# Self and latent attention of layer 0: from loops over four-tile slots in fp32 to an unrolled one-tile pipeline in three fp32r passes

**Trace summary.** How to read it: one execution, slowest core, us unless ns; L and a number is a source line. 1 busy time by engine, 2 the same in 40 slices (tenths; PEclk the granted TensorE clock), 3 DMA queues, 4 the chain that set the end, 5 groups by cost and what they waited for, 6 DMA issues and landing times. The chain is left out here.

```text
span 2011.1 us, 38810 instructions
## 1 busy us (share of the span) xinstructions
PE 1794.6 (89%) x14828; PEld 1334.5 (66%) x14829; DVE 942.5 (47%) x1496; ACT 618.0 (31%) x1294; POOL 505.9 (25%) x394
## 2 busy tenths in 40 slices
PE   7999999999967787769999986678599999999997
PEld 5777777777634444457888852335488888888885
DVE  2444444444424535455646403635807483866810
ACT  2433333333211010015555531112133333333332
POOL 1111111111000001005656530000134443443432
PEclk9999999999978887759999987979699999999998
DMA  7211111010030000045556726450716364654612
GB/s 242 84 43 32 42 42 42 31 42 31 2 118 3 3 22 2 13 147 161 169 167 170 239 68 245 175 188 21 239 38 193 102 192 117 197 170 136 198 21 58
DMA packets 112037, 211.45 MB, mean 105 GB/s; under 512 B 8680, under 2 KB 29288, under 8 KB 111920
## 3 DMA queue, kind: packets, MB, share of 16 engines
q1 hardware_dynamic: 101648, 186.10, 27.3%
q0 software_dynamic: 10304, 24.12, 6.4%
HBM read 188.89 MB, written 23.40 MB: 106 GB/s over the span
## 5 line engine op out<-in xcount | busy, mean ns | idle before, releaser
L1368 POOL TENSOR_TENSOR x_hl<-rows,x_hh 128x512 fp32r<-128x512 f32 x138 | 193.1, 1399 | 262.0 <-ACT x_hh L1412 261.2
L1492 PE MATMUL x_YP<-x_w2l,x_hh 128*128 128x512 f32 x552 | 229.2, 415 | 5.5 <-DVE x_w2l L1321 4.9
L1470 PE MATMUL x_HP<-x_w1l,x_xh 128*128 128x512 f32 x552 | 221.5, 401 | 3.9 <-ACT x_xh L1391 2.4
L1493 PE MATMUL x_YP<-x_w2h,x_hh 128*128 128x512 f32 x552 | 217.9, 395 | 0.0
L1471 PE MATMUL x_HP<-x_w1h,x_xh 128*128 128x512 f32 x552 | 217.4, 394 | 0.0
L1319 DVE CAST x_w1h<-x_stage 128x1024 fp32r<-128x1024 f32 x96 | 107.5, 1120 | 227.7 <-PE x_HP L1475 226.0
L1397 ACT ACTIVATE rows<-x_HP 128x512 f32<-128x512 f32 x138 | 82.5, 598 | 371.4 <-PE x_HP L1475 371.3
L308 POOL TENSOR_TENSOR c_ctxl<-c_raw,c_ctxh 128x1024 fp32r<-128x1024 f32 x30 | 71.1, 2372 | 389.3 <-ACT c_ctxh L464 389.3
L1475 PE MATMUL x_HP<-x_w1h,x_xl 128*128 128x512 f32 x552 | 149.8, 393 | 0.0
L1496 PE MATMUL x_YP<-x_w2h,x_hl 128*128 128x512 f32 x552 | 149.5, 393 | 0.0
L1321 DVE TENSOR_TENSOR x_w1l<-x_stage,x_w1h 128x1024 fp32r<-128x1024 f32 x96 | 126.8, 1321 | 7.2
(11 more groups left out here) (269 smaller groups left out, 3153.6 us busy)
## 6 DMA issues: line engine op xcount, KB each, us to landing
x_stage<-in_w SPq DMA_DIRECT2D x192, 512.0 KB, 4.1
l_ctxT<-in_ctxT SPq DMA_DIRECT2D x32, 516.0 KB, 8.8
c_raw<-in_ctxT SPq DMA_DIRECT2D x32, 512.0 KB, 3.7
l_ctxn<-in_ctx SPq DMA_DIRECT2D x32, 512.0 KB, 7.1
c_maskt<-in_mask SPq DMA_DIRECT2D x8, 514.0 KB, 4.3
rows_out<-rows SPq DMA_DIRECT2D x16, 256.0 KB, 2.3
sums<-x SPq DMA_DIRECT2D x2, 2048.0 KB, 12.6
s_wqkv<-in_wqkv SPq DMA_DIRECT2D x1, 3072.0 KB, 10.2
```

The costliest lines, as they stand in the source:

```text
L1368: pool.tensor_tensor(hl[:, 4 * c:4 * c + 4, :].rearrange("p k n -> p (k n)"), g[c % 2], hh[:, 4 * c:4 * c + 4, :].rearrange("p k n -> p (k ...
L1470: pe.matmul(HP[:, c % 2, :], xh[:, k, :], w1l[:, k, cols], start=(k == 0), stop=False)
L1492: pe.matmul(YP[:, 0, :], hh[:, k, :], w2l[:, k, :], start=(k == 0), stop=False)
L1493: pe.matmul(YP[:, 0, :], hh[:, k, :], w2h[:, k, :], start=False, stop=False)
```

**Old kernel.**

| | us |
|---|---|
| median of three runs | 2014.82 (2012.39 to 2015.34) |
| the profiled execution's own time | 2012.89 |
| its span in the trace | 2011.1 |
| TensorE busy over the span | 1794.6 (89%) |
| VectorE, ScalarE, GpSimd busy | 942.5, 618.0, 505.9 |
| `phase_self0`: load of `s_wqkv` issued | 572.47 |
| next phase's first load issued | 877.09 |

**Task.**

```python
# self attention, 16 heads of 32, causal over 32 tokens
qkv = x_normed @ qkv_weights                        # (1024, 512) @ (512, 1536)
a = softmax(mask(q @ k.T / sqrt(32)))
x = x + heads(a @ v)
# latent attention of the feed-forward part, 16 heads of 16, no mask
hs = ln(x)
Q = hs @ q_w + q_b; K = hs @ k_w + k_b; V = hs @ v_w + v_b    # K, V: 256 wide
attn = softmax(Q[..., :16] @ K.T / sqrt(16))
mla_out = concat(attn @ V, 0) @ o_w + o_b
probs = softmax(mla_out @ router_w + router_b)      # 8 experts, top 2, go to the mixture
```

**Modification.** The loop over slots is gone. All engines walk one unrolled list of periods -1 to 8, one tile further in each period: in period j tile j is projected and scored, tile j-1 has its self attention summed and its latent projections and scores made, tile j-2 its latent sums and output, tiles j-3 and j-4 their router transposes and logits. Projections are made in three fp32r passes of high and low parts (x high by w low, x high by w high, x low by w high); the weights are split on ScalarE and VectorE (some on GpSimd), the transposed rows on ScalarE and VectorE. The 64 products of 32x32 of a stage stand together, for one tile, between two projections. Five PSUM banks are shared out by a fixed order; scores have two, sums one. The loads of the weights come in pieces. The core of the diff:

```diff
-        wqkv = sb("wqkv", [P, K, 3 * D])
-        latw = sb("latw", [P, K, LC])
...
+        raw = {c: sb("raw" + c, [P, DEEP[c], WIDE[c]]) for c in CHUNKS}
+        high = {c: sb("high" + c, [P, DEEP[c], WIDE[c]], F32R) for c in CHUNKS}
+        low = {c: sb("low" + c, [P, DEEP[c], WIDE[c]], F32R) for c in CHUNKS}
...
-        R = [ctx.enter_context(nc.psum_tensor(f"s0_R{s}", [P, 512], F32)) for s in range(SL)]
-        AT = ctx.enter_context(nc.psum_tensor("s0_AT", [P, SL, 512], F32))
+        R = ctx.enter_context(nc.psum_tensor("s0_R", [P, 5, 512], F32))
+        SC = [ctx.enter_context(nc.psum_tensor(f"s0_SC{n}", [P, 512], F32)) for n in range(2)]
+        PV = ctx.enter_context(nc.psum_tensor("s0_PV", [P, 512], F32))
...
+            def low_x(n, t):
+                dve.wait_ge(xh_ready[n], t + 1)
+                dve.tensor_tensor(xl[n][:].rearrange("p k n -> p (k n)"), bank(f"XT{n}", t),
+                                  xh[n][:].rearrange("p k n -> p (k n)").bitcast(F32), ALU.subtract)\
+                   .then_inc(free[place[f"XT{n}", t][0]], 1)
...
-            with pe.Fori(0, T // SL) as it:
-                staggered([x_T(0, XT0), qkv, scores0, sum0, x_T(1, XT1), latent_qkv, scores1, sum1, out], GROUPS, it)
...
+            def project(name, t, i, x_high, x_low, low_ready):
+
+                deep, out = DEEP[name], bank(name, t)[:, 0:WIDE[name]]
...
+                if i < 2 * deep:
+                    op = pe.matmul(out, x_high[:, i // 2, :], (low, high)[i % 2][name][:, i // 2, :], start=(i == 0), stop=False)
+                else:
+                    op = pe.matmul(out, x_low[:, i - 2 * deep, :], high[name][:, i - 2 * deep, :], start=False, stop=(i == 3 * deep - 1))
...
+            for j in PERIODS:
+                if is_tile(j):
+                    for i in range(3 * K):
+                        self_project("Q", j, i)
+                if is_tile(j - 1):
+                    for h in range(H):
+                        sums(j - 1, h)
+                if is_tile(j):
+                    for i in range(3 * K):
+                        self_project("K", j, i)
+                if is_tile(j - 2):
+                    for h in range(H):
+                        latent_sums(j - 2, h)
+                if is_tile(j):
+                    for i in range(3 * K):
+                        self_project("V", j, i)
+                if is_tile(j - 1):
+                    x_T(1, j - 1)
+                if is_tile(j):
+                    for h in range(H):
+                        scores(j, h)
+                if is_tile(j - 1):
+                    for i in range(3 * K):
+                        latent_project("LQK", j - 1, i)
+                if is_tile(j - 2):
+                    latent_rows_T(j - 2)
+                if is_tile(j + 1):
+                    x_T(0, j + 1)
+                if is_tile(j - 1):
+                    for i in range(3 * K):
+                        latent_project("LV", j - 1, i)
+                if is_tile(j - 2):
+                    for i in range(6):
+                        out_project(j - 2, i)
+                if is_tile(j - 1):
+                    for h in range(H):
+                        latent_scores(j - 1, h)
...
```

More of the change, by code:

```diff
@@ L749, in phase_self0 @@
[L749 to L763, removed]
+        wide = lambda a, k: a.rearrange("p (k n) -> p k n", k=k)
@@ new lines, in phase_self0 @@
+        mhalf = sb("mhalf", [P, 1])
+        stats, mv, veps, rstd = ([sb(f"{a}{n}", [P, w]) for n in range(2)] for a, w in (("stats", 6), ("mv", 2), ("veps", 1), ("rstd", 1)))
+        xn = [sb(f"xn{n}", [P, D]) for n in range(2)]
+        xh, xl = ([sb(f"{a}{n}", [P, K, P], F32R) for n in range(2)] for a in ("xh", "xl"))
+        qT, kn, vn = sb("qT", [P, H, 32]), sb("kn", [P, D]), sb("vn", [P, D])
+        sm, pT = ([sb(f"{a}{n}", [P, H, S]) for n in range(2)] for a in ("sm", "pT"))
+        nm, rs, ri = ([sb(f"{a}{n}", [P, H]) for n in range(2)] for a in ("nm", "rs", "ri"))
@@ new lines, in phase_self0 @@
+        SC = [ctx.enter_context(nc.psum_tensor(f"s0_SC{n}", [P, 512], F32)) for n in range(2)]
+        PV = ctx.enter_context(nc.psum_tensor("s0_PV", [P, 512], F32))
+        PIECES = {c: K if c in "QKV" else 1 for c in CHUNKS}
+        chunk_in = {c: [sem(f"in{c}{i}") for i in range(PIECES[c])] for c in CHUNKS}
+        chunk_high, chunk_low = {c: sem("high" + c) for c in CHUNKS}, {c: sem("low" + c) for c in CHUNKS}
+        biases_in, mhalf_set, rows_stored = sem("biases_in"), sem("mhalf_set"), sem("rows_stored")
@@ new lines, in phase_self0 @@
+        var_ready, rstd_ready, xn_ready, xh_ready = ([sem(f"{a}{n}") for n in range(2)] for a in ("var_ready", "rstd_ready", "xn_ready", "xh_ready"))
+        made, free = ([sem(f"{a}{n}") for n in range(5)] for a in ("made", "free"))
+        sc_read = sem("sc_read")
+        sc_made, shifted, exp_done, pT_ready = (
+            [sem(f"{a}{n}") for n in range(2)] for a in ("sc_made", "shifted", "exp_done", "pT_ready"))
+        pv_made = [sem(f"pv_made{n}") for n in range(2)]
+        heads_read, ao_ready, aoh_ready, lqT_ready, rowsT_ready = (
+            sem(a) for a in ("heads_read", "ao_ready", "aoh_ready", "lqT_ready", "rowsT_ready"))
@@ new lines, in phase_self0 @@
+        x_added, lshift, lexp = sem("x_added"), sem("lshift"), sem("lexp")
+        BANK = {"Q": 0, "K": 1, "V": 2, "XT1": 3, "LQK": 4, "LV": 0, "AOT": 1, "XT0": 2, "OUT": 3, "LG": 1, "ROWST": 4}
+        ORDER = (("Q", 0), ("K", 0), ("V", 0), ("XT1", 1), ("LQK", 1), ("AOT", 2), ("XT0", -1), ("LV", 1), ("OUT", 2), ("LG", 4), ("ROWST", 3))
+        LAST_ORDERS = {T + 1: (("LG", 4), ("ROWST", 3), ("AOT", 2), ("LG", 3), ("OUT", 2)), T + 2: (("ROWST", 3), ("LG", 3))}
+        PERIODS = range(-1, T + 1)
@@ new lines, in phase_self0, with bank, wait_made, wait_read @@
+        place, counts = {}, [0] * 5
+        for j in range(-1, T + 3):
+            for name, lag in LAST_ORDERS.get(j, ORDER):
+                if 0 <= j - lag < T:
+                    counts[BANK[name]] += 1
+                    place[name, j - lag] = (BANK[name], counts[BANK[name]])
+        def bank(name, t):
+            return R[:, place[name, t][0], :]
+        def wait_made(eng, name, t):
+            eng.wait_ge(made[place[name, t][0]], place[name, t][1])
+        def wait_read(eng, name, t):
+            eng.wait_ge(free[place[name, t][0]], place[name, t][1])
@@ L783, in _ @@
             sp.wait_ge(rows_stored, 16 * T)
+        BIASES = 16 * 4
         @block.gpsimd
         def _(pool):
+            pool.memset(qpad[:], 0.0)
             pool.memset(mhalf[:], -0.5).then_inc(mhalf_set, 1)
             pool.wait_ge(mhalf_set, 1)
[L790 to L807, removed]
+            def rsqrt(n, t):
+                pool.wait_ge(var_ready[n], t + 1)
+                pool.tensor_tensor(rstd[n][:], veps[n][:], mhalf[:], ALU.pow).then_inc(rstd_ready[n], 1)
@@ new lines, in low_chunk @@
+            def low_chunk(c):
+                pool.wait_ge(chunk_high[c], 1)
+                pool.tensor_tensor(piece(low, c, 0), piece(raw, c, 0), piece(high, c, 0).bitcast(F32), ALU.subtract).then_inc(chunk_low[c], 1)
+            for j in PERIODS:
+                if is_tile(j - 1):
+                    rsqrt(1, j - 1)
+                    pool.wait_ge(xn_ready[1], j)
+                    pool.tensor_tensor(x[:, j - 1, :], x[:, j - 1, :], xn[1][:], ALU.add).then_inc(x_added, 1)
+                if is_tile(j + 1):
+                    rsqrt(0, j + 1)
+                if j == 0:
+                    for c in ("LQK", "LV", "OUT"):
+                        low_chunk(c)
@@ L809, in _ @@
         @block.vector
         def _(dve):
[L811 to L832, removed]
@@ L928, in _ @@
-            for s in range(SL):
-                last = dve.memset(qpad[s][:], 0.0)
-            last.then_inc(qpad_zero, 1)
-            for free in r_free + at_free:
-                dve.sem_inc(free, 1)
-            with dve.Fori(0, T // SL) as it:
-                staggered([norm0, q_T, softmax0, add_heads, None, latent_qkv, softmax1, latent_out, latent_biased], GROUPS, it)
-            router_vector(dve, core, lg, lmax, lsum, linv, AT[:, 0, :], rb, logits_made, lshift, lexp)
+            by_head = lambda a: a.rearrange("p (h k) -> p h k", h=H)
@@ new lines, in _, with variance, normed @@
+            flat = lambda a: a.rearrange("p h k -> p (h k)")
+            def variance(n, t):
+                dve.drain()
+                dve.bn_stats(stats[n][:], x[:, t, :])
+                dve.drain()
+                dve.bn_aggr(mv[n][:], stats[n][:])
+                dve.drain()
+                dve.tensor_scalar(veps[n][:], mv[n][:, 1:2], EPS, None, ALU.add).then_inc(var_ready[n], 1)
+            def normed(n, t):
+                dve.wait_ge(rstd_ready[n], t + 1)
+                if t > 0:
+                    wait_made(dve, f"XT{n}", t - 1)
+                    if n == 1:
+                        dve.wait_ge(x_added, t)
```

(336 more changed lines are left out.)

209 lines of the change are left out of this document (56 added, 153 removed).

**After the run.**

| | before | after |
|---|---|---|
| median, us | 2013.61 (2010.19 to 2015.34, 4 runs beside those of after) | 1933.6 (1931.56 to 1934.92, 4 runs) |
| span of the profiled execution | 2011.1 | 1933.1 |
| the phase, from its first load to the next phase's first | 304.6 | 223.6 |

The ratio is 0.96, 95% interval 0.9584 to 0.9615: 80 us less, all of it in the phase (81.0 us; what lies outside it differs by 3 us). The time lies in the range, at its lower end; the forecast gave 57 us of the 80.

A forecast was written before the change was run, and what follows sets the result against it. TensorE was taken to bound the rewritten phase: 202 us busy, 8 of issue gaps and 35 idle make about 245 instead of 305 us; of 60 us off, 3 were held back, giving 1957 us, range 1932 to 1986.

The forecast's parts named there:

- The bound: In the rewritten phase: TensorE bounds it, by its own work (236.8 of 305 us) and 68 us standing still.
- The issue gaps: In the phase's rows of 32x32 products: 43 us of issue gaps fall to 8, another 35 us less.
- The passes: In the phase's projections: fp32r passes replace fp32 products, about 158 us busy becomes perhaps 123, 35 us less.
- the 29 expected: Forecast for plain fp32 projections in the new pipeline: 26 us more at full clock, about 29 with half-clock stretches.
- Filling, draining and waits: In the phase's new pipeline: some 25 us idle at the ends, perhaps 10 us of waits in the periods.
- the 245 forecast: Length of the rewritten phase: 202 us busy, plus 8, plus 35 idle, about 245 us instead of 305.
- The other side: In the phase: gaps stay at 32 rows, VectorE's chain adds 5 us a tile; kernel about 2040 us; slower: 0.05.

**Why the prediction was right, and where its sum was not.**

**The main cause.** The phase became 81.0 us shorter because TensorE, which bounds it, now hardly stands still for want of instructions (37.4 us of such waits became 7.9), and so is also granted the higher clock for longer; the cheaper passes are the smaller part. One run had the new pipeline with plain fp32 products in place of the passes. Between the kernel before and that one, the records of TensorE are the same 4624, and the phase goes from 304.6 to 237.5 us: 47.0 us less idle time (67.8 to 20.8), 37.7 of them in what the profile puts down to issue (43.1 to 5.4), and 20.1 us less busy time (236.8 to 216.7) at a clock of 0.92 instead of 0.81. The passes then take off 13.9.

**The bound** was named rightly. In the steady part of the kernel after TensorE is busy for 25.00 us of a window of 25.00 (650 to 675 us), and VectorE for 18.

**The issue gaps** (of 43 us, 8 should stay). 7.9 us stayed. They went because the rows of small products no longer abut. Instructions come in packets of 16384 bytes, which are 128 small products with their weight loads. Such a row runs through in 1.2 us, and in a long row about 2.4 us more pass from the start of the next packet until TensorE goes on, so packets start some 3.4 to 3.7 us apart. Before, rows of 256 to 512 records came in one piece, and 18 of 20 gaps ended 1.25 to 1.60 us after a packet had landed (the other two, 5.7 us together, when VectorE had transposed the exponentials); now most rows of 128 stand behind a projection of nearly 3 us. With the same instructions reordered so that two rows meet twice a period, the issue gaps rose from 7.9 to 18.6 us and the phase by 19.7. With the old kernel's loop merely written out, they stayed at 43.7 us and the phase at 304.0. So it is the order, and not that the loop was written out. The Trainium skill, in "Runtime: NRT & Kernel Launch", section "Instruction fetch mechanics", says that instructions are refilled in blocks of 16 KiB, 256 instructions; by the size of the packets the trace agrees. It calls the cost of crossing a block "mostly hidden" and gives TensorE a store of 2048 instructions. That would be 1024 records with their loads; here a row stopped after 217, so on the cost of short products the measurement decides. It also advises unrolling against stalls at branches, which changed nothing here with two turns.

**The passes** (35 us less busy time, 237 down to 202). The total was nearly right, 198.5, but for another reason than was given, and so in part by luck. In the same pipeline the passes save 18.2 us of busy time (216.7 to 198.5). The other 20.1 us of the 38.3 came with unchanged products, from the clock. The time of the phase at half clock (1.2 instead of 2.4 GHz) fell from 117 us to 40 in the pipeline with plain products; TensorE was busy for 76 and 27 us of these, and half of the difference is 24 us, about what was measured. The prediction took the clock as something to be had in passing (114 us of passes "at full clock", 123 at the one granted), and not as what the gaps had cost.

**Why three cheaper passes gave 13.9 us and not the 29 expected of them by the sum of their lengths.** At full clock they are worth what was reckoned (26 us): taking half of the busy time at half clock off, TensorE's work is 216.7 - 13.6 = 203.1 us with plain products and 198.5 - 21.7 = 176.8 with passes, 26.3 less. 8 us of it go back to the clock (TensorE is busy at half clock for 43 us instead of 27) and 4.3 to idle time (25.1 instead of 20.8). Shorter projections bring the rows of small products closer together (22.6 us a tile instead of 24.6, medians) and have less time to cover a packet: between 590 and 760 us the issue gaps are 7.3 us against 0.8, in the whole phase 7.9 against 5.4. That the passes cause these gaps by their length fits, but was not isolated. One such gap of the kernel after, with its price: the scores stop after 102 records for 1.54 us, and right behind them the clock is half for 6.8 us (a pass of Q starts every 0.43 us instead of 0.23).

```profile
681.02 1.07 PE L1112 MATMUL s_SC<-s_lkT,s_lqT 32*32 32x32 f32 x102
683.63 0.43 PE L1112 MATMUL s_SC<-s_lkT,s_lqT 32*32 32x32 f32 x26 [1.54 <-issue]
...
687.56 0.63 PE L1087 MATMUL s_R<-s_highQ,s_xh 128*128 128x512 f32 x1
687.99 0.63 PE L1087 MATMUL s_R<-s_lowQ,s_xh 128*128 128x512 f32 x1
```

**Filling, draining and waits** (forecast: 25 us idle at the ends and 10 in the periods). This is the term that was mis-sized, and with 18 of the 21 us by which the phase came out shorter than the 245 forecast it is nearly the whole error. Apart from the issue gaps TensorE is idle for 17.2 us, not 35: 11.9 at the ends (up to 590 us and from 760) and 5.3 between them. The first projection starts 4.4 us after the first load is issued (576.5 against 572.1), because the weights come and are split in pieces; before it was 10.3 us, and its last wait was for the one load of all of them. The end costs little, since the router's transposes and logits of earlier tiles fill it: from 776 us on TensorE is idle for 7 of 20 us. The kernel before had 27 us of router work behind its loop with TensorE at a clock of 0.66. In the periods there are few waits; that is laid to every product's operands being made several stages ahead, which no run tests.

**The other side** (gaps stay at each of 32 rows, and VectorE's chain adds 5 us a tile: 2040 us) did not come. (Its terms, 202 busy, 35 idle, 70 of gaps and 40 of VectorE, add up to 347 us, not to the 330 that it gave.) Seven issue waits were left before the rows, and between 620 and 755 us there is no wait for VectorE at all.

**What stays open.** What gaps cost in clock is shown only as a sum: with the rows moved together 14 us more of idle time came with 13 us more at half clock and 5.6 us more of busy time. Not every gap is followed by half clock: of the 13 issue gaps of over 1 us in the changed kernel and in that run, 9 were, within 1.4 us of their end, and 4 of 1.5 to 1.6 us were not. What decides it was not found. Nor was the order tried in the old kernel, with its rows kept apart inside the loop, nor the passes alone in the old kernel, so the split into 67.1 and 13.9 us holds for passes that come on top of the pipeline.

**What to carry to other kernels.**

Look at how many small products stand in a row, not only at how long each takes: once they run through faster than their instructions arrive, the row stops for 1.3 to 3.1 us at a time, and the profile puts it down to "issue". Check each such gap against the packets and the operands: two of 20 here were waits for VectorE. Put large products between rows, one row for about 3 us of other work, before thinking of cheaper arithmetic. Count an idle time of TensorE more than once where the clock falls behind it, and test a saving in products in the final order: here a work of 26 us was worth 14.

**What the runs showed of the hardware.**

- In 18 of 20 gaps of over 1 us that end on "issue" amid short products, TensorE was waiting for instructions: packets of 16384 bytes took 0.9 to 1.8 us to come, and TensorE went on 1.25 to 1.60 us after they had landed. Apart from one pair, they did not start less than 3.2 us apart in any of the five traces, with the loop or without it. Inside a row of 512 records a packet started as TensorE stopped, and 2.4 us passed until it went on.
- The same 4624 matmul records kept TensorE busy for 236.8 us at a mean clock of 0.81 and for 216.7 us at 0.92; what differed was the idle time between them, 67.8 and 20.8 us.
- Three fp32r passes of 512 columns start 0.23 us apart at full clock and 0.43 at half, the records of an fp32 product 0.43 apart at full clock: 0.69 us against 0.86 for the same product.
